# Features by node tile, a deeper pipeline behind layer 1, and sums of layer 2 kept transposed in a four-layer graph network

## Chip, cores and metric

The kernel runs on one core of a Trainium2 chip. The metric is the device time of one execution in microseconds, the median of three runs. The profile is of one more execution of the same program, with a time of its own.

## What is computed

Four graph layers follow each other on 2048 nodes with 512 features and 32768 edges, sorted by destination. Each is a residual with a layer norm:

```python
x = layernorm(x + L0(x))   # h = x @ w.T; out = segment_sum(edge_weight * h[dst], src)
x = layernorm(x + L1(x))   # msg = relu(x[src] + edge_attr_64 @ W_e + b_e); h = (1 + eps) x + segment_sum(msg, dst)
                           # h = silu(bn(h @ W1 + b1)); return silu(bn(h @ W2 + b2))
x = layernorm(x + L2(x))   # below
x = layernorm(x + L3(x))   # layernorm(x @ W_self.T + mean(x[src]) @ W_neigh.T + bias) * gamma + beta
```

bn is a normalisation of each feature over all nodes. Layer 2, for the four blocks of 128 channels (s0 and the three components of s1):

```python
x0, x1 = x[:, :128] @ W_up0, x[:, 128:] by component @ W_up1
w1, w2, w3, w4 = split(mlp(edge_attr_8))              # an MLP of four weights per edge, 4 x 128 values
s0, s1 = x0[src], x1[src];  y0, y1 = edge_attr_4[:, 0], edge_attr_4[:, 1:4]
m0 = [w1 * s0 * y0,  w4 * sum_m(s1_m * y1_m) / sqrt(3)]          # 2 x 128
m1 = [w2 * s0 * y1_m,  w3 * s1_m * y0]   for m in 0..2             # 6 x 128
out = segment_sum([m0, m1], dst) @ [W_out0, W_out1] / 10
```

## The kernel before

Everything is in Bass, each engine with its own instruction stream; semaphores order them. Nodes are in NT = 16 tiles of 128. The edges are laid out in slots of 128 rows (a slot tile), two slot tiles for one group of one node tile: ST = 288 slot tiles for layers 1 to 3 and 272 for layer 0. A pass over edges is a loop of slot tiles: GpSimd gathers the 128 source rows by an indirect DMA into one of eight buffers gath, VectorE or GpSimd makes a 128 x 128 one-hot of destinations, and TensorE multiplies one-hot and messages into a PSUM bank, which VectorE adds to the node tile's rows in acc. x_res holds the features [128, 16, 512], acc the sums, [128, 16 x 1024] in layer 2.

**The start.** SP loads the keys, fills the table slots_by_dst with padding (L319, 11.5 MB), and then stages the edge rows, 16 slot tiles at a time in two halves (stage_edges, stage_rows), which GpSimd scatters into the table with 256 indirect DMAs (L482). ScalarE waits for the fill (s_fill), loads x as one 4 MB DMA (L581), w0 (1 MB) and seven small tensors, waits for x, and then goes through the node tiles: copy0 (a copy of the features), turned0 (the transposed tile out of PSUM), project0 (the projection out of PSUM, stored to projected_0). TensorE transposes (L1036) and multiplies by w0 (L1049). TensorE's counts(1) for VectorE's slot computation stands in the middle of these nodes. Then VectorE and ScalarE make one-hots with which TensorE places the layer 0 slots (place0). Layer 0's gathers stand on GpSimd behind the last scatter.

**Behind layer 1** (`back1` to `up1`). hT holds the second product transposed. ScalarE makes Silu with batch norm for a node tile in four pieces of 128 columns into gath[2..3] (act1, L832); TensorE transposes them into bank 0 or 1 (L1223); VectorE adds them to x_res (L1675) and takes bn_stats (L1677). After all 16 nodes come the 16 aggregates (L1682), one Sqrt on ScalarE (L839), one reciprocal, and for each node two normalisations on VectorE, one into gath[4..5] for TensorE (L1692), one in place (L1695). TensorE transposes the normalised tile (uturn, banks 2 and 3), ScalarE copies it out (keep1, L848), TensorE multiplies by W_up (L1252), ScalarE evacuates it scaled into gath[0..1] (L859), SP stores it to nodes_2 (L414). These gath buffers alternate, so an evacuation waits for the store two nodes earlier. The two last blocks of the edge MLP follow on the same engines, then layer 2's edges.

**Layer 2's edges** (`edges2`). Per slot tile VectorE makes six products of 128 x 128, prod[0..5] (L1713 to L1723), and ScalarE the one-hot scaled by each of the four y, scaled[0..3] (L891). TensorE makes the MLP's last product (L1276, L1277, two passes in fp32r), and sums: one-hot as weights, products as the moving operand (L1292 to L1296, fp32, each matmul two passes in the trace). VectorE adds two banks to acc every second slot tile (L1746), [nodes, 8 x 128 channels]. SP loads the hidden rows of the MLP half by half (stack2, L424).

**Layer 2's nodes** (`copy2`, `turned2n`, `nodes2`). ScalarE copies a node's 1024 sums to dn (L918), TensorE transposes them (L1311), ScalarE evacuates them to dnT in two pieces (L928), TensorE multiplies by W_out (L1326, banks 4 and 5), VectorE adds x_res times a constant (L1761, L1762) into dz, takes statistics (L1547, L1550), ScalarE the root (L706), VectorE the reciprocal (L1555) and the normalisation into x_res (L1562). SP stores it to nodes_3 (L442). GpSimd clears `seen` after the first copy and half of acc after the last (L551).

**Layer 3.** When all stores have landed GpSimd gathers (L495). SP loads w3 (2 MB), bias, gamma and beta behind the stores (L446 to L448); VectorE waits for these four loads (s_dense, L1780) before its first one-hot. During the edges one node tile per turn of 16 slot tiles is multiplied by W_self (own3); the product with W_neigh and the norms follow behind the edges.

## Time and profile before

| | us |
|---|---|
| median of three runs (lowest to highest) | 2714.86 (2705.74 to 2717.33) |
| profiled execution | 2714.32 |
| its span, first to last instruction | 2712.4 |
| TensorE busy | 2373.4 (87%) |
| VectorE busy | 2041.9 (75%) |
| GpSimd busy | 1645.9 (61%) |
| ScalarE busy | 1299.8 (48%) |

Engines in the rows: PE is TensorE, PEld its weight loads (beside PE), DVE VectorE, ACT ScalarE, POOL GpSimd, SP SyncE; a q behind a name is its queue of DMA issues. A row's line number is one of the kernel. Starts and windows are in us from the start of the span. Matmuls are pipelined, so a PE group of n instructions lasts less than n times its mean; a wait in brackets names what ended it.

### The profile page before, as it was taken

What the parts mean: (1) busy time and instruction counts of PE and PEld (TensorE: products, weight loads), DVE (VectorE), ACT (ScalarE), POOL (GpSimd) and SP (SyncE); (2) the same over time, 40 slices, a digit from 0 to 9 for tenths busy, and PEclk for the clock granted to TensorE, in tenths of its full rate; (3) what the DMA queues carried; (4) which work ended last, traced back from release to release, by engine and by line L of the source; (5) the groups of instructions that cost most, each with busy time, mean ns of one, the idle gap of its engine ahead of it and who ended that gap; (6) DMA issues with size and microseconds to landing.
All of it is one profiled execution on the core that took longest, in us unless ns stands there. A gap on an engine that the chain in (4) does not pass through costs nothing.

```text
span 2712.4 us, 49621 instructions
## 1 busy us (share of the span) xinstructions
PE 2373.4 (87%) x9340; PEld 1414.7 (52%) x9340; DVE 2041.9 (75%) x5269; ACT 1299.8 (48%) x3440; POOL 1645.9 (61%) x1731
## 2 busy tenths in 40 slices
PE   1977729999939999989997899999999977999987
PEld 0466614444426666644444677777777773333333
DVE  7599928878779999962105599999999965666648
ACT  1488823333246666551325677777777650101005
POOL 4777777777757666630002577777777616777742
PEclk9999959999969999999997899999999998999999
DMA  9422248888857777760000544544445326777751
GB/s 315 117 61 60 66 151 283 287 288 289 270 168 221 217 217 218 216 116 0 0 0 29 163 146 146 153 142 145 147 147 151 113 77 214 203 204 204 204 113 63
DMA packets 222538, 428.77 MB, mean 158 GB/s; under 512 B 100368, under 2 KB 102032, under 8 KB 222352
## 3 DMA queue, kind: packets, MB, share of 16 engines
q0 software_dynamic: 99072, 308.37, 39.0%
q1 hardware_dynamic: 117184, 109.56, 12.9%
q10 hardware_dynamic: 6224, 10.20, 1.1%
q8 instruction: 21, 0.34, 0.1%
q14 instruction: 37, 0.30, 0.0%
HBM read 363.65 MB, written 62.13 MB: 157 GB/s over the span
## 4 chain that ended last, share of the span: by engine, by line
PE 39%; DVE 20%; issue 11%; DMA 7%; DVEq 4%; ACT 2%; POOL 2%; SPq 0%; POOLq 0%; ACTq 0%
PE bank L1112 8%; PE bank L1118 6%; DMA gath<-nodes,idx 5%; PE bank L1211 4%; PE bank L1198 4%; PE bank L1179 3%; DVE dot L1718 3%; DVE acc L1746 3%; DVE dot L1713 3%; PE bank L1089 2%; DVE msg L1612 2%; DVE prod L1723 2%; PE bank L1292 1%; PE bank L1153 1%; PE bank L1354 1%
## 5 line engine op out<-in xcount | busy, mean ns | idle before, releaser
L495 POOL DMA_INDIRECT gath<-nodes,idx x576 | 563.4, 978 | 232.2 <-issue 133.0
L535 POOL DMA_INDIRECT gath<-nodes,idx x288 | 294.4, 1022 | 214.2 <-PE bank L1296 83.0
L891 ACT ACTIVATE scaled<-wbuf,slot 128x128 f32<-128x128 f32 x1152 | 364.2, 387 | 0.4 <-POOL wbuf L524 0.4
L482 POOL DMA_INDIRECT slots_by_dst<-stage_d,drow x256 | 274.3, 1072 | 115.0 <-issue 74.4
L1118 PE MATMUL bank<-gath,wbuf 128*128 128x512 f32 x576 | 295.6, 619 | 51.5 <-DVE wbuf L1511 27.0
L495 POOL DMA_INDIRECT gath<-projected,idx x272 | 261.4, 961 | 85.6 <-issue 61.2
L1294 PEld LDWEIGHTS bank<-prod,scaled 128*128 128x128 f32 x1728 | 238.4, 192 | 138.8 <-issue 138.8
L1292 PE MATMUL bank<-prod,scaled 128*128 128x512 f32 x576 | 294.6, 593 | 0.0
L1112 PE MATMUL bank<-gath,small 128*128 128x512 f32 x544 | 263.4, 602 | 10.6 <-DVE small L1508 4.4
L1528 DVE TENSOR_TENSOR acc<-acc,bank 128x512 f32 x272 | 186.8, 687 | 94.4 <-PE bank L1112 80.8
L1294 PE MATMUL bank<-prod,scaled 128*128 128x128 f32 x1728 | 239.7, 275 | 0.0
L1179 PE MATMUL bank<-msg,oh 128*128 128x512 f32 x432 | 220.5, 592 | 0.5 <-ACT msg L738 0.5
L1069 PE MATMUL bank<-of_tile,of_lane 128*128 128x272 f32 x1024 | 169.3, 307 | 56.0 <-ACT of_lane L637 55.5
L1118 PEld LDWEIGHTS bank<-gath,wbuf 128*128 128x128 f32 x576 | 96.4, 190 | 220.3 <-issue 191.5
L738 ACT ACTIVATE msg<-msg 128x512 f32<-128x512 f32 x216 | 136.4, 631 | 149.3 <-DVE msg L1612 149.3
L887 ACT ACTIVATE dot<-gath,slot 128x128 f32<-128x128 f32 x288 | 115.1, 400 | 187.0 <-DVE prod L1723 186.5
L1153 PE MATMUL bank<-we_hi,rowT 128*128 128x512 f32 x288 | 195.8, 680 | 9.7 <-DVE msg L1612 8.1
L1612 DVE TENSOR_TENSOR msg<-bank,gath 128x512 f32<-128x512 f32 x288 | 196.1, 681 | 10.5 <-PE bank L1154 7.0
L524 POOL TENSOR_SCALAR wbuf<-iota,slot 128x128 f32<-128x128 f32 x288 | 181.2, 629 | 9.4 <-PE bank L1296 0.2
L1746 DVE TENSOR_TENSOR acc<-acc,bank 128x512 f32 x288 | 183.1, 674 | 3.2 <-PE bank L1296 2.8
L1069 PEld LDWEIGHTS bank<-of_tile,of_lane 128*128 128x128 f32 x1024 | 140.5, 188 | 85.5 <-DVE of_lane L1465 56.5
L1112 PEld LDWEIGHTS bank<-gath,small 128*128 128x128 f32 x544 | 96.2, 191 | 129.9 <-issue 97.1
(244 smaller groups left out, 4902.9 us busy)
## 6 DMA issues: line engine op xcount, KB each, us to landing
acc<-slots_by_dst SPq DMA_DIRECT2D x70, 320.0 KB, 4.7
last_parts<-hidden SPq DMA_DIRECT2D x36, 512.0 KB, 3.9
gath<-nodes,idx POOLq DMA_INDIRECT x864, 3.6
slots_by_dst<-pad_d SPq DMA_DIRECT2D x1, 11520.0 KB, 35.2
hidden<-last_hi SPq DMA_DIRECT2D x72, 128.0 KB
hidden<-last_lo SPq DMA_DIRECT2D x72, 128.0 KB
stage_d<-in_edge_attr SPq DMA_DIRECT2D x32, 256.0 KB
nodes<-gath SPq DMA_DIRECT2D x32, 256.0 KB, 2.0
```

The lines of the kernel that those rows point to most:

```text
L482: pool.indirect_dma_start(slots_d, bass.IndirectOffsetOnAxis(ap=drow[:, h, k:k + 1], axis=0), stage_d[:, h, k, :], None).then_inc(sem(f"s_ ...
L495: pool.indirect_dma_start(gath[k][:, :], None, source, bass.IndirectOffsetOnAxis(ap=idx[:, h, k:k + 1], axis=0))\
L535: pool.indirect_dma_start(gath[k][:, :], None, table[1], bass.IndirectOffsetOnAxis(ap=idx[:, h, k:k + 1], axis=0))\
L891: nc.scalar.activation(scaled[j % 4][:, m, :], oh2[:, k, :], ACT.Copy, scale=y[:, m:m + 1])\
L1069: ins = nc.tensor.matmul(bank[value][:, 0:ST0], of_lane[j % 4][:, value, :], of_tile[j % 4][:, :], start=isinstance(i, int) and i == 0 and ...
L1112: nc.tensor.matmul(bank[j % 4][:, :], oh[:, k, :], gath[k][:, :], start=True, stop=True)\
L1118: nc.tensor.matmul(bank[j // 2 % 4][:, :], oh[:, k, :], gath[k][:, :], start=j % 2 == 0, stop=j % 2 == 1)\
L1179: nc.tensor.matmul(bank[4 + j // 2 % 2][:, :], oh1[:, j % H8, :], msg[j % 4][:, :], start=j % 2 == 0, stop=j % 2 == 1).then_inc(sem("L1_se ...
L1292: nc.tensor.matmul(bank[b][:, :], o[:, 0, :], q[:, 1:5, :], start=first, stop=last)
L1294: nc.tensor.matmul(bank[2 + b][:, P * m:P * m + P], o[:, 1 + m, :], q[:, 0, :], start=first and m == 0, stop=False, skip_group_check=True)
L1612: v.tensor_tensor(msg[j % 4][:, :], bank[j % 4][:, :], gath[k][:, :], ALU.add).then_inc(sem("L1_add"), 1)
L1746: ins = v.tensor_tensor(at, at, bank[2 * part + b][:, :], ALU.add)
```

## The change

Four parts:

- **Features.** ScalarE waits until both halves of the first staged edge rows have landed, loads x node tile by node tile, two ahead and then one in each copy0, and issues the seven small loads after the projection instead of before.
- **Behind layer 1.** Silu is made in place in hT, 16 pieces of 512 columns. The transposes go into four banks, three node tiles ahead of VectorE. One loop does sum, statistics and aggregate of node n, and the normalisation of node n - 5; roots and reciprocals go by four nodes. TensorE, ScalarE do the projection of earlier nodes in the same loop. The normalised copy for TensorE is gone; it transposes out of x_res.
- **Layer 2's sums.** The operands change sides: products are the weights, one-hots move. The sums are kept transposed in acc, so the node stage has no copies, no transposes and no evacuations of them. It has four banks and four dz buffers; the norm's last operation is made by ScalarE with a scale and a shift. GpSimd's memsets wait for L2_acc and for the eighth node's matmuls.
- **Layer 3's weights.** w_self, bias and beta are loaded before layer 2's second turn, w_neigh and gamma once 64 slot tiles of layer 3 are summed; TensorE and GpSimd wait for them behind the edges.

```diff
# start, ScalarE
-            act.wait_ge(sem("s_fill"), 16)
-            load(x_res[:, :, :], a["x"].rearrange("(n p) d -> p n d", p=P), "s_x")
+            for h in range(2):
+                act.wait_ge(sem(f"s_stage_d{h}"), 48)
+            load_x(0, 0)
+            load_x(0, 1)
             load(w0, a["w0"].rearrange("(k p) n -> p k n", p=P), "s_dense")
...
+                act.wait_ge(sem(f"s_x{s}"), turn * 16 + 16)
+                load_x(i, ss + 2)
                 wait(act, sem("L0_tr"), n - 1)
                 nc.scalar.activation(dense0[:, s, :], x_res[:, bass.ds(n, 1), :], ACT.Copy).then_inc(sem("L0_hs"), 1)
# behind layer 1, ScalarE
+            def silu2(piece):
+                c, g = divmod(piece, 4)
+                at = hT[:, g, c * 512:c * 512 + 512]
+                nc.scalar.activation(at, at, ACT.Silu, bias=bshift[:, g:g + 1], scale=bscale[:, g:g + 1]).then_inc(sem("L1_sT"), 1)
...
+            for piece in range(16):
+                silu2(piece)
+            for n in range(4, NT + 6):
+                if n % 4 == 0 and n <= NT:
+                    root1(n // 4 - 1)
+                if 5 <= n < NT + 5:
+                    keep1(n - 5)
+                if n >= 6:
+                    up1(n - 6)
# behind layer 1, TensorE
+            def back1(n):
+                pe.wait_ge(sem("L1_sT"), 4 * (n // 4) + 4)
+                wait(pe, sem("L1_z"), n - 3)
+                for g in range(4):
+                    ins = nc.tensor.transpose(back[n % 4][:, P * g:P * g + P], hT[:, g, n * P:n * P + P], ident[:, :])
...
+            for n in range(3):
+                back1(n)
+            for n in range(NT + 6):
+                if n + 3 < NT:
+                    back1(n + 3)
+                if 5 <= n < NT + 5:
+                    uturn(n - 5)
+                if n >= 6:
+                    up1(n - 6)
# behind layer 1, VectorE
+            for n in range(NT):
+                dve.wait_ge(sem("L1_btr"), n + 1)
+                v.tensor_tensor(x_res[:, n, :], x_res[:, n, :], back[n % 4][:, :], ALU.add).then_inc(sem("L1_z"), 1)
+                dve.wait_ge(sem("L1_z"), n + 1)
+                step(v.bn_stats(nst[:, n, :], x_res[:, n, :]))
+                v.bn_aggr(nmv[:, n, :], nst[:, n, :]).then_inc(sem("L1_mv"), 1)
+                if n % 4 == 0 and n > 0:
+                    inverse1(n // 4 - 1)
+                if n >= 5:
+                    normed1(n - 5)
+            inverse1(NT // 4 - 1)
+            for n in range(NT - 5, NT):
+                normed1(n)
# layer 2's edges, TensorE
-                    nc.tensor.matmul(bank[b][:, :], o[:, 0, :], q[:, 1:5, :], start=first, stop=last)
-                    for m in range(3):
-                        nc.tensor.matmul(bank[2 + b][:, P * m:P * m + P], o[:, 1 + m, :], q[:, 0, :],
-                                         start=first and m == 0, stop=False, skip_group_check=True)
-                    nc.tensor.matmul(bank[2 + b][:, 3 * P:4 * P], oh2[:, j % H8, :], q[:, 5, :], start=False, stop=last,
+                    for c in range(4):
+                        nc.tensor.matmul(bank[b][:, P * c:P * c + P], q[:, 1 + c, :], o[:, 0, :], start=first and c == 0,
+                                         stop=last and c == 3, skip_group_check=True)
+                    nc.tensor.matmul(bank[2 + b][:, 0:3 * P], q[:, 0, :], o[:, 1:4, :], start=first, stop=False,
+                                     skip_group_check=True)
+                    nc.tensor.matmul(bank[2 + b][:, 3 * P:4 * P], q[:, 5, :], oh2[:, j % H8, :], start=False, stop=last,
# layer 2's nodes, TensorE
+            for n in range(NT):
+                s = n % 4
+                wait(pe, sem("L2_nz"), n - 3)
...
+                        ins = nc.tensor.matmul(bank[4 + s][:, P * m:P * m + P], acc[:, at:at + P], wo[:, 2 * min(m, 1) + r, :],
+                                               start=r == 0, stop=r == 1)
# layer 2's nodes, ScalarE
+            def normed2(n):
+                act.wait_ge(sem("L2_sh"), n + 1)
+                nc.scalar.activation(x_res[:, n, :], dz[n % 4], ACT.Identity, bias=sh0[:, n % 4:n % 4 + 1],
+                                     scale=sc0[:, n % 4:n % 4 + 1]).then_inc(sem("x_norm"), 1)
# layer 2's nodes, GpSimd
-            pool.wait_ge(sem("L2_hs"), 1)
+            pool.wait_ge(sem("L2_acc"), NG)
             pool.memset(seen[:, :, :].bitcast(F32), 0.0).then_inc(sem("s_az"), 1)
-            pool.wait_ge(sem("L2_hs"), NT)
+            pool.wait_ge(sem("L2_mm"), NT // 2)
# SP
+            load(w_self, a["w3"].rearrange("(k p) n -> p k n", p=P)[:, 0:4, :], "s_dense")
+            load(bias3, a["bias"], "s_dense")
+            load(beta3, a["beta"], "s_dense")
             with sp.Fori(1, TURNS - 1) as i:
                 stack2(i)
...
+            sp.wait_ge(sem("L3_seg"), 4 * U)
+            load(w_neigh, a["w3"].rearrange("(k p) n -> p k n", p=P)[:, 4:8, :], "s_dense")
+            load(gamma3, a["gamma"], "s_dense")
```

VectorE's part of the node stage (sum2, then shift2 one node later: reciprocal, and shift = -mean x reciprocal) has the form of layer 0's loop (moments0, shift0, L1564 to L1581).

## Rows read from the trace of the kernel before

**Rows 1.** The page: the span.
```profile
span 2712.4 us, 49621 instructions
```

**Rows 2.** Stages: window, length; busy PE PEld DVE ACT POOL; clock; DMA share.
```profile
350.00:395.00 45.00, 0.00 (x0) 0.00 (x0) 3.89 (x10) 5.72 (x5) 32.85 (x36) 0.51 0.49 148
...
1530.00:2174.00 644.00, 642.90 (x3450) 476.11 (x3448) 632.37 (x1716) 452.60 (x1493) 463.87 (x562) 1.00 0.48 142
```

**Rows 3.** Timeline, the fill: start, us, engine, line, tiles, count, wait before.
```profile
43.74 5.13 POOL L482 DMA_INDIRECT slots_by_dst<-stage_d,drow  x1 [0.30 <-issue]
...
49.18 8.36 POOL L482 DMA_INDIRECT slots_by_dst<-stage_d,drow  x1 [0.30 <-issue]
```

**Rows 4.** Chain of waits before the first gathers: start, us, what.
```profile
394.81 2.20 DMA slots_by_dst<-stage_d,drow
```

**Rows 5.** Timeline, layer 2's node stage and the start of layer 3.
```profile
2174.53 1.28 DVE L1746 TENSOR_TENSOR acc<-acc,bank 128x512 f32 x2 [2.18 <-PE bank L1296]
...
2177.05 3.56 PE L1311 MATMUL bank<-ident,dn 128*128 128x128 f32 x16 [2.82 <-ACT dn L918]
...
2207.26 0.29 DVE L1761 SCALAR_TENSOR_TENSOR wbuf<-bank,x_res 128x128 f32<-128x128 f32 x1 [0.25 <-DVE x_res L1562]
...
2208.05 0.69 DVE L1547 BATCH_NORM_STATS2 stats<-wbuf 128x6 f32<-128x512 f32 x1
...
2216.01 6.92 POOL L551 MEMSET acc<- 128x8192 f32 x1 [35.53 <-ACT dn L918]
...
2217.61 5.60 DVE L1562 TENSOR_SCALAR x_res<-wbuf,mv,rstd 128x512 f32 x1
...
2234.57 1.02 POOL L495 DMA_INDIRECT gath<-nodes,idx  x1 [11.63 <-DMA nodes<-x_res]
...
2249.63 0.87 DVE L1511 TENSOR_SCALAR wbuf<-iota,slot 128x128 f32<-128x128 f32 x4 [17.72 <-DMA wbuf<-in_beta]
...
2252.88 0.94 POOL L495 DMA_INDIRECT gath<-nodes,idx  x1 [8.54 <-PE bank L1118]
```

**Rows 6.** One line from 2250 us on: count, ns min/median/max, first and last start.
```profile
L495 POOL DMA_INDIRECT gath<-nodes,idx x280: 940/946/1482, 2252.9 to 2611.2; - x140
```

**Rows 7.** Timeline, behind layer 1: its start.
```profile
1448.31 24.73 ACT L832 ACTIVATE gath<-hT,bshift,bscale 128x128 f32<-128x128 f32 x64
...
1451.17 0.69 DVE L1675 TENSOR_TENSOR x_res<-x_res,bank 128x512 f32<-128x512 f32 x1 [3.37 <-PE bank L1223]
...
1452.71 0.69 DVE L1675 TENSOR_TENSOR x_res<-x_res,bank 128x512 f32<-128x512 f32 x1
```

**Rows 8.** Timeline, behind layer 1: first norm, last evacuation, first gather.
```profile
1477.53 0.55 DVE L1692 TENSOR_SCALAR gath<-x_res,nmv,nstd 128x512 f32<-128x512 f32 x1
...
1504.93 0.60 ACT L859 ACTIVATE gath<-bank 128x512 f32<-128x512 f32 x1 [0.93 <-DMA nodes<-gath]
...
1508.10 0.95 POOL L535 DMA_INDIRECT gath<-nodes,idx  x1 [49.05 <-DMA nodes<-gath]
```

**Rows 9.** Timeline, layer 1: sixteen Silu activations of 512 columns in place.
```profile
1330.69 11.38 ACT L808 ACTIVATE acc<-acc,bshift,bscale 128x512 f32<-128x512 f32 x16
```

**Rows 10.** Timeline, layer 0's norm loop, one turn.
```profile
769.18 0.68 DVE L1566 BATCH_NORM_STATS2 stats<-acc 128x6 f32<-128x512 f32 x1
...
770.40 0.68 DVE L1566 BATCH_NORM_STATS2 stats<-acc 128x6 f32<-128x512 f32 x1
```

**Rows 11.** Timeline, layer 2's sums on TensorE, one slot tile.
```profile
1801.75 0.83 PE L1294 MATMUL bank<-prod,scaled 128*128 128x128 f32 x6
...
1803.11 1.02 PE L1292 MATMUL bank<-prod,scaled 128*128 128x512 f32 x2
```

**Rows 12.** The page, costliest groups: xcount | busy, mean ns | idle before.
```profile
L1294 PEld LDWEIGHTS bank<-prod,scaled 128*128 128x128 f32 x1728 | 238.4, 192 | 138.8 <-issue 138.8
L1292 PE MATMUL bank<-prod,scaled 128*128 128x512 f32 x576 | 294.6, 593 | 0.0
...
L1294 PE MATMUL bank<-prod,scaled 128*128 128x128 f32 x1728 | 239.7, 275 | 0.0
```

More of the change, by code:

```diff
@@ L261, in build @@
         iota_b = iota[:, 0:NT]
+        back = [bank[k] for k in (0, 1, 6, 7)]
         b1, g1, be1 = (bn_in[:, 8 * k:8 * k + 8] for k in range(3))
@@ L624, in project0 @@
                     act.dma_start(proj0[bass.ds(n * P, P), :], dense0[:, 4 + s, :]).then_inc(sem(f"L0_pst{s}"), 16)
-            turns(act, NT // 2, project0)
+            turns(act, NT // 2, project0, last=2)
+            for k in range(2):
+                load(we_f[EA * k:EA * k + EA, :], a["L1_gnn_W_e"], "s_we")
+            load(be[:, :], a["be"], "s_we")
+            load(bn_in[:, :], a["bn"], "s_we")
+            load(eps1[:, :], a["eps"], "s_we")
+            for k in range(2):
+                load(wup[:, k, :], a[f"L2_gnn_W_up{k}"], "s_wup")
             act.wait_ge(sem("s_loc1"), 1)
@@ L1239, in uturn, with up1 @@
                 ins.then_inc(sem("L1_utr"), 1)
+            def up1(n):
+                s = n % 2
+                pe.wait_ge(sem("L1_uT"), n + 1)
+                wait(pe, sem("L1_ub"), n - 1)
+                for m in range(4):
+                    ins = nc.tensor.matmul(bank[4 + s][:, P * m:P * m + P], gath[6 + s][:, P * m:P * m + P],
+                                           wup[:, min(m, 1), :], start=True, stop=True)
+                ins.then_inc(sem("L1_umm"), 1)
             pe.wait_ge(sem("s_wup"), 32)
```

271 lines of the change are left out of this document (75 added, 196 removed).

## The prediction

> **What bounds the kernel now.** I read the span first [rows 1], then the chain of waits, then the busy time of each stage, then the timeline of the few stretches that the change touches. No engine bounds the whole; each stage has its own limit, so a change is worth what it does to the limit of its stage.
>
> Between 350 and 395 us TensorE does nothing (0.00 of 45 us) and VectorE 3.89 us, while GpSimd is busy for 32.85 us and takes most of the rest between two issues [rows 2]: everything waits for GpSimd's 256 scatters of edge rows. Two early ones took 5.13 and 8.36 us [rows 3], against the 0.95 us of an indirect DMA of GpSimd that is not held up (as the gathers below). The chain of waits passes through the last scatter at 394.81 [rows 4], so these two are on the path to the end.
>
> In layer 2's edge loop TensorE is busy for 642.90 of 644 us [rows 2] and bounds it.
>
> Layer 2's node stage begins when the last sum is in acc, at 2174.53 + 1.28 = 2175.8 us. Layer 3's first gather is issued at 2234.57, VectorE then waits 17.72 us for beta and starts at 2249.63, and GpSimd, eight gathers ahead, stands for 8.54 us until 2252.88 [rows 5]. From there on the gathers set the pace: 280 of them, of a median 946 ns each, start between 2252.9 and 2611.2 [rows 6], 1.28 us apart. So what counts in this stage is when the gathers can start and go on.
>
> Behind layer 1, the stage runs from 1448.31 [rows 7] to the first gather of layer 2 at 1508.10 [rows 8]; its second half is paced by the stores of the projected rows: the last evacuation at 1504.93 waited 0.93 us for a store to land [rows 8].
>
> **The change part by part.**
>
> (a) Features by node tile. The one 4 MB load becomes 16 loads of 256 KB, held back until both halves of the first edge rows have landed. Removed is the crowd of descriptors in which scatters 3 and 4 were stuck: at most 5.13 + 8.36 - 2 x 0.95 = 11.6 us [rows 3]. What may stay is the part due to w0 and the first two tiles, 1.5 of the 5 MB of x and w0: 30% of 11.6 is 3.5 us, which leaves 8.1. I take -10 (range -8 to -12), as the waiting scatter's own bytes are few and the queue is now short. Edits at no cost here: TensorE's projection starts earlier; each of its tiles gets one more DMA issue on ScalarE; and seven small loads (weights, biases, eps, wup) now stand behind the projection on ScalarE's queue, ahead of the scaling for the slot tables. At some 0.5 us each that is 4 us, hidden by the 45 us in which TensorE idles for the scatters [rows 2]; without that cover it would cost 4. The new wait of ScalarE for the two halves has only these copies and the projection queued behind it, with the same cover.
>
> (b) Behind layer 1. ScalarE now makes Silu in place, 16 pieces of 512 columns; such pieces took 11.38 / 16 = 0.71 us each [rows 9] instead of 24.73 / 64 = 0.39 us for 128 columns [rows 7]. The first node needs four pieces, 2.8 us, and then what VectorE waited before: its first sum started 1451.17 - 1448.31 = 2.86 us after ScalarE, of which 4 x 0.39 was Silu [rows 7], so 1.3 us. VectorE starts at 1452.5. From there VectorE is the limit: sum and statistics repeat every 1452.71 - 1451.17 = 1.54 us [rows 7], the aggregate adds about 0.18 (an estimate: a third of what a turn of layer 0's norm loop has beside its statistics, 1.22 - 0.68 = 0.54, for three small operations [rows 10]), the one normalisation 0.55 [rows 8] (the second copy goes). 16 x 2.27 = 36.3 us. Four inverses wait for ScalarE's roots, which now stand between its copies and evacuations, and the last is queued behind evacuations that themselves wait for TensorE: I estimate 5 us for the four (1 to 8). VectorE ends at 1493.8. Its last five norms (2.75 us) come after the last inverse, so the norm of node 11 ends at 1491.6; its transposes (0.5) and copy (0.6) come ahead of evacuation 10 on ScalarE, which starts at 1492.7. Six evacuations remain, at no worse than the second half's pace, (1504.93 - 1477.53) / 16 = 1.71 us [rows 8]: the last at 1501.3, the first gather 1508.10 - 1504.93 = 3.17 us later, at 1504.4. That is -4 (range -9, with VectorE's pace alone, to +3, with more waits for roots). TensorE's MLP passes start behind the same evacuation, so layer 2's edges shift with it. GpSimd's memset of acc stands at the start of this stage, ahead of the first normalisation. SP's stores are moved past nothing.
>
> (c) Layer 2's sums. Per slot tile the columns stay 1024 in fp32 (two passes each). Weight loads go from five to six, so twelve passes instead of ten. A pass of 128 columns takes (0.83 - 0.275) / 5 = 0.111 us and a pass of 512 takes 1.02 - 0.593 = 0.427 us [rows 11, 12], so 384 take 0.320. Before: 2 x 0.427 + 8 x 0.111 = 1.742; after: 10 x 0.111 + 2 x 0.320 = 1.750. 288 x 0.008 = +2.3 us. The two added weight loads I cost at nothing: those of the six short passes have a mean of 192 ns [rows 12] and fit into passes 111 ns apart, so they run beside other work. The bound on the other side is a load that nothing hides: 2 x 288 x 0.192 = +111 us. I take the hidden end, since those six passes already have exactly this form; for the range +0 to +6. VectorE's sums keep their shapes.
> The Trainium skill has a rule against this edit (TensorE: Matmul & The Clock Gate, Part 3, The mechanism): a weight load overlaps a matmul in flight only when it goes to other row groups of the array. All loads here fill the whole array; the 0.111 us between short passes speaks against the rule.
>
> (d) Layer 2's nodes. The sums now lie transposed in acc: gone are 16 copies of 1024 columns, 128 transposes and 32 evacuations, and the norm itself moves to ScalarE. VectorE is next in line: per node the two combining operations, 2208.05 - 2207.26 = 0.79 us [rows 5], and statistics, aggregate, inverse and shift, which in the same form in layer 0 repeat every 770.40 - 769.18 = 1.22 us [rows 10]; 16 x 2.01 = 32.2 us. The first waits for node 0's sixteen passes: 1.8 us at 0.111, or 3.56 if the clock has fallen, as for the sixteen at 2177.05 [rows 5]. I take the middle: VectorE starts at 2178.7 and ends at 2210.9. The last norm's root and activation add one more turn, 1.2, and the store with its landing 3.17 - 0.60 = 2.57 [rows 8]: first gather at 2214.7. In the kernel before, the ninth gather at 2252.88 less eight of 1.28 gives an unbroken row of gathers that starts at 2242.6. Since w_self, bias and beta are loaded during the edge loop, VectorE's 17.72 us for beta goes, and nothing holds the gathers up: -28 us. Best end -30. Worst end: the 5.60 us of the normalisation at 2217.61 [rows 5] lies under GpSimd's memset of 6.92 us at 2216.01 [rows 5]; if each of the two memsets (moved to earlier points) held VectorE as long, 11 us would be lost, -17. I take no loss: what was held there is the normalisation from SBUF to SBUF, and that leaves VectorE.
> New waits: VectorE waits for all 16 norms before layer 3's one-hots; behind it stand only these, and the first gather has to be issued and land in the same time.
>
> (e) The moved loads. w_self, bias and beta (1.5 MB) stand on SP ahead of the hidden rows of slot tile 16, some 8 x 2.2 us away: nothing. w_neigh and gamma (1.25 MB) come after slot tile 64 of layer 3, in the stretch that the gathers pace, eight deep; behind them on SP stand only the output stores. +1 us (0 to +5).
>
> Sum: -10 - 4 + 2.3 - 28 + 1 = -38.7. The profiled execution took 2714.32 us, 1.9 more than its span of 2712.4; the median of the runs is 2714.86. Forecast 2714.3 - 38.7 = 2676 us.
>
> **The rivals.**
> 1. The scatters stay stuck: w0 (1 MB) goes out in one piece together with the first tiles. Then (a) gives nothing: 2686. For it: nothing else in the trace separates x from w0; against it: x is four fifths of the bytes and descriptors.
> 2. Layer 2's node stage is bound by TensorE at its low clock: sixteen passes in 3.56 us [rows 5] instead of 2.01 per node, 16 x 1.55 = 25 us less gain: 2701. For it: TensorE has less to do and waits for VectorE's banks. Against it: it has 1.8 us of work in each 2.01.
> 3. Nothing of the last 17.72 us is won, because the one-hots wait for something else: the gathers would start at 2214.7 but break as before, 8.5 us: 2684.
> 4. Slower: the added weight loads of layer 2's sums are exposed, as no pass hides a load whose operand VectorE has just written (weights are now prod, not the scaled one-hots). +111 instead of +2.3: 2785; it decides against the change from (38.7 + 2.3) / 288 = 0.14 us per slot tile. For it: TensorE has no slack there. Against it: 0.111 us per short pass with its own load.
> By the page's rule of (c) the price would be of this kind, the loads being to the same row groups, and the kernel slower; by the trace it gets this small chance.
>
> **How the numbers follow.** Forecast 0.75, rival 1 0.08, rival 2 0.07, rival 3 0.05, rival 4 0.05. The bounds of (a) to (e) sum to 2714.3 - 52 = 2662 and 2714.3 - 11 = 2703; all five at one end is unlikely, and the three executions before spread from 2705.74 to 2717.33, so I take 2658 to 2694, which holds rivals 1 and 3. About 0.5% (13.6 us, 2701.3) is what a measurement of this kernel tells from no change. Faster by more: 0.75 + 0.08 + 0.05 and half of rival 2, less a little for several bad ends together: 0.89. Within it: 0.06. Slower: 0.05.
>
> **What would show it.** (a) No scatter of several us before 60 us; the last scatter some 10 us earlier. (b) First gather of layer 2 some 4 us earlier against the end of layer 1's second product; VectorE without long waits. (c) Pace of a slot tile 2.21 to 2.23 us. (d) 2.0 us per node on VectorE, 39 us from the last sum to layer 3's first gather, no wait for beta. (e) No gap in the gathers around slot tile 64. Wrong would be: TensorE at half clock in the node stage, or a slot tile of 2.3 us and more.

## The result and the profile after

The kernel after takes 2677.64 us (median of 4 runs, 2671.95 to 2678.88), the kernel before beside it 2711.86 us: ratio 0.987, 95% interval 0.9843 to 0.9898. Beside the experiments on another chip it took 2671.13 us against 2710.32, ratio 0.9859 (0.984 to 0.9878). The forecast was 2676 us. The profiled execution of after took 2671.95 us, with a span of 2669.9, 42.5 less than before [rows 1]. The medians fell by less, 34.2 us on the first chip and 39.2 on the second, so what follows divides the difference of one pair of executions.

Here is how the 42.5 us divide, by the starts of the same events in both traces (us). The column of others has the same stretch in the traces of the unchanged kernel after and of its edits below, wherever the edit does not touch the stretch (7 to 12 traces a row):

| from / to | before | after | others | difference | term |
|---|---|---|---|---|---|
| start to the first Silu behind layer 1 | 1448.31 | 1449.11 | 1444.8 to 1448.9 | +0.8 | (a) |
| to layer 2's first gather | 59.79 | 55.11 | 52.7 to 55.5 | -4.7 | (b) |
| to the first edge product | 17.12 | 15.27 | 13.7 to 17.2 | -1.8 | (b) |
| to the last sum | 649.31 | 648.23 | 648.3 to 650.2 | -1.1 | (c) |
| to layer 3's first gather | 60.04 | 37.04 | 37.0 to 37.3 | -23.0 | (d) |
| to its last gather | 376.63 | 367.68 | 365.1 to 368.4 | -9.0 | (d), (e) |
| to the end | 101.2 | 97.5 | 99.6 to 103.1 | -3.8 | none |

The sum is near the forecast, but (a) gave nothing, and other terms gave more than I had put on them. In four rows (the start, the first edge product, the sums and the end) the kernel before lies within the range of the others, so their differences can be chance; the first gather of layer 2 and both rows of layer 3 are clear of it. The rows of after follow in the order of the terms.

(a) The fill, timeline (start, us, engine, line, operation, wait before), GpSimd and VectorE together:
```profile
40.96 1.17 POOL L475 DMA_INDIRECT slots_by_dst<-stage_d,drow  x1 [34.56 <-DMA drow<-row]
...
43.61 4.42 DVE L1359 TENSOR_TENSOR acc<-hi_f,iota 128x4096 f32<-128x4096 f32 x1
43.73 5.13 POOL L475 DMA_INDIRECT slots_by_dst<-stage_d,drow  x1 [0.31 <-issue]
...
48.07 8.69 DVE L1362 TENSOR_TENSOR_SCAN acc<-acc 128x4096 f32<-128x4096 f32 x1
49.17 8.36 POOL L475 DMA_INDIRECT slots_by_dst<-stage_d,drow  x1 [0.30 <-issue]
...
99.38 4.41 POOL L475 DMA_INDIRECT slots_by_dst<-stage_d,drow  x1 [0.30 <-issue]
```
The two slow scatters of [rows 3] are there to the hundredth of a microsecond, though x now comes in small pieces; the last scatter stands at 395.1 us, against 394.81 [rows 4]. What they share is a neighbour on VectorE: the first ends at 48.86, 0.83 us after the comparison of the sort (48.03), the second at 57.53, 0.77 us after the running sum (56.76).

(b) Behind layer 1, timeline of VectorE (sum, statistics, aggregate, norm; a reciprocal of four roots), and the gather:
```profile
1453.30 0.69 DVE L1618 TENSOR_TENSOR x_res<-x_res,bank 128x512 f32<-128x512 f32 x1 [4.71 <-PE bank L1197]
...
1463.83 0.52 DVE L1613 TENSOR_SCALAR x_res<-x_res,nmv,nstd 128x512 f32<-128x512 f32 x1
...
1465.80 0.51 DVE L1613 TENSOR_SCALAR x_res<-x_res,nmv,nstd 128x512 f32<-128x512 f32 x1
...
1490.44 0.18 DVE L1609 RECIPROCAL nstd<-nstd 128x4 f32<-128x4 f32 x1 [3.31 <-ACT nstd L839]
1490.53 2.34 DVE L1613 TENSOR_SCALAR x_res<-x_res,nmv,nstd 128x512 f32<-128x512 f32 x5
...
1504.22 0.95 POOL L528 DMA_INDIRECT gath<-nodes,idx  x1 [44.37 <-DMA nodes<-gath]
```
A node takes VectorE 1465.80 - 1463.83 = 1.97 us; the reciprocals wait for ScalarE (3.31 us for the last).

(c) The page, layer 2's sums: weight load and product of the 128-column passes, then the 384-column ones:
```profile
L1266 PEld LDWEIGHTS bank<-scaled,prod 128*128 128x128 f32 x2304 | 302.0, 191 | 24.9
...
L1266 PE MATMUL bank<-scaled,prod 128*128 128x128 f32 x2304 | 303.8, 275 | 0.0
...
L1268 PE MATMUL bank<-scaled,prod 128*128 128x384 f32 x576 | 233.9, 488 | 0.0
```
The loads are as long as before [rows 12]. Three edge products in a row, one per slot tile, near the start of a turn of sixteen, in the kernel after and then in the kernel before:
```profile
1630.59 0.48 PE L1249 MATMUL bank<-we_hi,last_parts 128*128 128x512 f32 x1
...
1632.81 0.48 PE L1249 MATMUL bank<-we_hi,last_parts 128*128 128x512 f32 x1
...
1635.13 0.50 PE L1249 MATMUL bank<-we_hi,last_parts 128*128 128x512 f32 x1
```
```profile
1636.54 0.48 PE L1276 MATMUL bank<-we_hi,last_parts 128*128 128x512 f32 x1
...
1638.75 0.48 PE L1276 MATMUL bank<-we_hi,last_parts 128*128 128x512 f32 x1
...
1641.29 0.19 PEld L1276 LDWEIGHTS bank<-we_hi,last_parts 128*128 128x128 f32 x1 [0.27 <-DVE prod L1723]
1641.29 0.50 PE L1276 MATMUL bank<-we_hi,last_parts 128*128 128x512 f32 x1
```
The pitch, from one edge product to the next, is 2.22 us (before 2.21). The interval over the second slot tile of a turn is longer, 2.32 us (before 2.54), and in the kernel before its row says why: TensorE waits 0.27 us for VectorE's products.

(d) Layer 2's nodes and layer 3's start, timeline, and below it the busy times of two stretches (length; PE, PEld, DVE, ACT, POOL; granted clock; DMA):
```profile
2167.72 1.28 DVE L1676 TENSOR_TENSOR acc<-acc,bank 128x512 f32 x2 [2.24 <-PE bank L1270]
...
2171.14 0.29 DVE L1687 SCALAR_TENSOR_TENSOR wbuf<-bank,x_res 128x128 f32<-128x128 f32 x1 [2.14 <-PE bank L1284]
...
2183.00 0.69 DVE L1692 BATCH_NORM_STATS2 stats<-wbuf 128x6 f32<-128x512 f32 x1
2183.68 6.93 POOL L544 MEMSET acc<- 128x8192 f32 x1 [11.10 <-PE bank L1284]
...
2184.86 0.69 DVE L1692 BATCH_NORM_STATS2 stats<-wbuf 128x6 f32<-128x512 f32 x1
...
2204.76 1.03 POOL L488 DMA_INDIRECT gath<-nodes,idx  x1 [14.15 <-DMA nodes<-x_res]
```
```profile
2169.00:2200.00 31.00, 28.85 (x256) 28.66 (x256) 27.23 (x91) 15.07 (x29) 10.44 (x2) 1.00 0.30 111
2586.00:2600.00 14.00, 13.62 (x62) 8.86 (x63) 2.70 (x8) 2.79 (x5) 0.27 (x1) 0.88 0.00 0
```
VectorE turns once in 2184.86 - 2183.00 = 1.86 us, also under the memset; TensorE keeps a granted clock of 1.00, 2.4 GHz. The wait for beta of [rows 5] is gone.

(e) Layer 3's gathers, timeline, behind the load of w_neigh:
```profile
2289.32 0.38 SPq L311 DMA_DIRECT2D wbuf<-in_w  x1
...
2300.51 0.94 POOL L488 DMA_INDIRECT gath<-nodes,idx  x1 [1.16 <-PE bank L1094]
2302.21 0.94 POOL L488 DMA_INDIRECT gath<-nodes,idx  x1 [0.77 <-PE bank L1094]
...
2305.20 0.94 POOL L488 DMA_INDIRECT gath<-nodes,idx  x1 [2.04 <-PE bank L1094]
```
Three pauses, 3.97 us in all where 3 x 0.30 is usual: 3.1 us. The kernel before has none there.

### The profile page after: what moved, and what is told of

It is laid out like the page before. It is cut to its first block, busy times and chain, and to the rows that moved or that the text cites. A ratio compares the mean times of both kernels' runs of the same rounds, so it can differ in the third digit from the quotient of the medians.

```text
span 2669.9 us, 49851 instructions
## 1 busy us (share of the span) xinstructions
PE 2346.3 (88%) x9788; PEld 1461.2 (55%) x9788; DVE 2019.8 (76%) x5256; ACT 1268.8 (48%) x3363; POOL 1643.5 (62%) x1731
## 4 chain that ended last, share of the span: by engine, by line
PE 60%; DVE 8%; DMA 8%; issue 4%; ACT 2%; DVEq 2%; POOL 1%; SPq 0%; POOLq 0%; ACTq 0%
PE bank L1266 10%; PE bank L1088 8%; PE bank L1268 7%; PE bank L1094 6%; DMA gath<-nodes,idx 5%; PE bank L1187 4%; PE bank L1174 4%; PE bank L1155 4%; PE bank L1249 3%; PE bank L1250 2%; PE bank L1270 2%; PE bank L1065 2%; DVE msg L1549 2%; PE bank L1129 2%; PE bank L1309 1%
## 5 line engine op out<-in xcount | busy, mean ns | idle before, releaser
L1266 PEld LDWEIGHTS bank<-scaled,prod 128*128 128x128 f32 x2304 | 302.0, 191 | 24.9
L1266 PE MATMUL bank<-scaled,prod 128*128 128x128 f32 x2304 | 303.8, 275 | 0.0
L1268 PE MATMUL bank<-scaled,prod 128*128 128x384 f32 x576 | 233.9, 488 | 0.0
```

The costliest lines, as they stand in the source:

```text
L1266: nc.tensor.matmul(bank[b][:, P * c:P * c + P], q[:, 1 + c, :], o[:, 0, :], start=first and c == 0, stop=last and c == 3, skip_group_check ...
L1268: nc.tensor.matmul(bank[2 + b][:, 0:3 * P], q[:, 0, :], o[:, 1:4, :], start=first, stop=False, skip_group_check=True)
```

## The experiments

Each is an edit to the kernel after. Stages are compared by their length in the trace, since the start of layer 2 alone moves by some 5 us between executions: its first gather came at 1504.22 in the profile above and at 1498.99 in another of the same kernel.

### What holds the scatters: x in one load

```
-            load_x(0, 0)
-            load_x(0, 1)
+            load(x_res[:, :, :], a["x"].rearrange("(n p) d -> p n d", p=P), "s_x")
```


> Edit to the kernel after: the features come in one 4 MB transfer again, issued behind the filling of the slots; the rest stays. Theory A (my forecast's step: scatters 3 and 4 are stuck in the crowd of x's descriptors): with the crowd back the two scatters last at least their 5.13 and 8.36 us and more scatters are slow, and the last scatter comes some 10 us behind the 395.1 us of the kernel after, which is 10 us on the time. Theory B (they wait for VectorE, which at 43.6 and 48.1 us starts two long operations with both inputs in SBUF): the same 5.13 and 8.36 us, last scatter at 394 to 396 us, time within 3 us of the kernel after (2672 to 2679).

The scatters took 5.13 and 8.35 us, at 43.75 and 49.19; the last stood at 394.62 us. Time 2673.68 us, ratio 0.9866 (0.9849 to 0.9882). The last scatter did not move back by 10 us, so theory A falls: the stalls are the same with the crowd of x's descriptors and without it. The projection did run later (the sort's second part, which waits for TensorE, came 7.7 us later), and that too was hidden.

### VectorE's second sort held back

```
             dve.wait_ge(sem("s_rows"), 1)
+            dve.wait_ge(sem("s_scat_d0"), 16 * H8)
             bins(1, 0, loc_f[:, :], bin_s)
```


> Edit to the kernel after: VectorE waits, ahead of the second turn of the sort, until the first eight scatters have landed; nothing else changes, the small loads of x included. Theory B (a scatter that meets a long VectorE operation with two SBUF inputs waits for its end): scatters 3 and 4 last about 1.0 us each, and one scatter each behind the eighth lasts up to 5 and 9 us, beside the comparison (4.4 us) and the running sum (8.7 us); the sum of the stalls is the same, so the last scatter stays at 393 to 396 us and the time within 3 us of the kernel after. Theory A (crowd of descriptors): the stalls stay at 43.7 and 49.2 us, whatever VectorE does.

Timeline, the same stretch:
```profile
54.33 4.43 DVE L1359 TENSOR_TENSOR acc<-hi_f,iota 128x4096 f32<-128x4096 f32 x1
54.44 5.15 POOL L475 DMA_INDIRECT slots_by_dst<-stage_d,drow  x1 [0.30 <-issue]
58.79 8.69 DVE L1362 TENSOR_TENSOR_SCAN acc<-acc 128x4096 f32<-128x4096 f32 x1
59.89 8.36 POOL L475 DMA_INDIRECT slots_by_dst<-stage_d,drow  x1 [0.30 <-issue]
```
The stalls moved with VectorE, by 10.7 us, and kept their length. Scatters 3 and 4 took 0.96 us each; last scatter 394.48, time 2671.41 us. The loads of x and w0 were where they had been. So the scatters wait for VectorE, and not for a load.

### One input of the sort in PSUM

```
-                step(v.tensor_copy(hi_f[:, :], hi_i[:, :]))
+                step(v.tensor_copy(hi_p, hi_i[:, :]))
...
-                step(v.tensor_tensor(is_bin, expand(hi_f[:, :], 1, NT), expand(iota_b, 2, ET), ALU.is_equal))
+                step(v.tensor_tensor(is_bin, expand(hi_p, 1, NT), expand(iota_b, 2, ET), ALU.is_equal))
...
-                step(v.tensor_tensor_scan(count.rearrange("p b t -> p (b t)"), flat, flat, 0.0, ALU.add, ALU.bypass))
+                step(v.tensor_tensor_scan(count.rearrange("p b t -> p (b t)"), flat, hi_p[:, 0:1].broadcast_to([P, NT * ET]), 0.0, ALU.add, ALU.bypass))
...
-                step(v.tensor_tensor(gcmp[turn], expand(gend[:, :], 1, groups), expand(iota[:, 0:groups], 2, NT), ALU.is_le))
+                step(v.tensor_copy(gend_p, gend[:, :]))
+                step(v.tensor_tensor(gcmp[turn], expand(gend_p, 1, groups), expand(iota[:, 0:groups], 2, NT), ALU.is_le))
```
hi_p and gend_p are columns of bank[3], which is free during the sort.

> Edit to the kernel after: in the sort the comparison, the running sum and the comparison of the group ends each read one input from PSUM in place of SBUF; the work is the same. Theory B (the second SBUF input holds the scatter): the scatters at 43.7, 49.2 and 99.4 us, which last 5.13, 8.36 and 4.41 us in the kernel after, last about 1 us each; the last scatter comes 4.2 + 7.4 + 3.4 = 15 us earlier, at about 380 us, and the time falls by 12 to 15 us, to about 2663. Theory B' (any long VectorE operation holds them, whatever its inputs): no change, 395 us. Theory A (crowd of descriptors): no change either.

Timeline:
```profile
44.11 4.42 DVE L1361 TENSOR_TENSOR acc<-bank,iota 128x4096 f32<-128x4096 f32 x1
45.22 0.96 POOL L475 DMA_INDIRECT slots_by_dst<-stage_d,drow  x1 [0.30 <-issue]
46.48 0.96 POOL L475 DMA_INDIRECT slots_by_dst<-stage_d,drow  x1 [0.31 <-issue]
47.74 0.96 POOL L475 DMA_INDIRECT slots_by_dst<-stage_d,drow  x1 [0.30 <-issue]
48.57 8.69 DVE L1364 TENSOR_TENSOR_SCAN acc<-acc,bank 128x4096 f32<-128x4096 f32 x1
49.01 0.95 POOL L475 DMA_INDIRECT slots_by_dst<-stage_d,drow  x1 [0.30 <-issue]
```
The same VectorE operations, as long as before, and the scatters run beside them at 0.96 us. The last scatter came at 379.74, 15.4 us earlier, and the time fell to 2656.05 us, ratio 0.9801 (0.9785 to 0.9818), beside 2671.41 to 2673.68 of the other three versions on that chip (the 2663 expected was reckoned from the 2677.64 of the first chip). Theory B holds, B' and A fall: it is the second input in SBUF. The Trainium skill (SBUF — State Buffer, Who interferes with whom) says that a VectorE instruction with two SBUF inputs contends with a GpSimd instruction that reads SBUF, and that the one issued second blocks until the first ends. The trace agrees: in the kernel after, the scatter of 43.73 was issued 0.12 us behind the comparison and ended 0.83 us after it. Two stalls were left, 2.86 and 2.02 us at 91.25 and 94.41, beside the ranking and halving operations, which still read SBUF twice.

### The long operations in pieces

```
-                step(v.tensor_tensor(is_bin, expand(hi_f[:, :], 1, NT), expand(iota_b, 2, ET), ALU.is_equal))
+                for b in range(NT):
+                    step(v.tensor_tensor(is_bin[:, b:b + 1, :], expand(hi_f[:, :], 1, 1), expand(iota_b[:, b:b + 1], 2, ET), ALU.is_equal))
...
-                step(v.tensor_tensor_scan(count.rearrange("p b t -> p (b t)"), flat, flat, 0.0, ALU.add, ALU.bypass))
+                for b in range(NT):
+                    at = slice(ET * b, ET * b + ET)
+                    step(v.tensor_tensor_scan(counted[:, at], flat[:, at], flat[:, at], counted[:, ET * b - 1:ET * b] if b else 0.0, ALU.add, ALU.bypass))
```
Here counted is count, laid out flat.

> Edit to the kernel after: the comparison (4096 columns) and the running sum (4096 columns) of the sort are each issued as 16 operations of 256 columns. Theories B and B' (the scatter waits for the end of one VectorE operation): no scatter waits for more than one piece of about 0.3 to 0.6 us, so of the 11.6 us at 43.7 and 49.2 us some 8 to 10 are gained, the 4.41 us at 99.4 stays, last scatter at 385 to 388 us, time about 9 us below the kernel after. Theory A: no change, 395 us.

Eight scatters took 1.07 to 1.14 us and seven 1.27, against 0.96: 3 us of stall in place of 11.6, as expected. But the last scatter came at 393.77, 1.3 us earlier in place of the 7 to 10 expected: the pieces are also in the first sort, ahead of the first scatter, and their 30 extra operations put that from 40.96 to 47.58 us. Time 2671.65 us, so the 9 us that I expected did not come. The mechanism is confirmed; the cost of the pieces, some 0.2 us each, I had left out.

### Layer 3's own weights late, and all of them late

```
-            load(w_self, a["w3"].rearrange("(k p) n -> p k n", p=P)[:, 0:4, :], "s_dense")
-            load(bias3, a["bias"], "s_dense")
-            load(beta3, a["beta"], "s_dense")
             with sp.Fori(1, TURNS - 1) as i:
                 stack2(i)
...
+            sp.wait_ge(sem("L2_mm"), NT)
+            load(w_self, a["w3"].rearrange("(k p) n -> p k n", p=P)[:, 0:4, :], "s_dense")
+            load(bias3, a["bias"], "s_dense")
+            load(beta3, a["beta"], "s_dense")
             sp.wait_ge(sem("L3_seg"), 4 * U)
```


> Edit to the kernel after: the half of layer 3's weights for the node's own features, the bias and the beta are loaded behind the last node of layer 2 again, behind its table rows on the queue of SyncE, in place of ahead of layer 2's loop. Theory A (my forecast: of the 28 us of the node stage, part is the wait of VectorE for beta, which held the gathers 8.54 us): the wait comes back, shortened because half of the weights come later still; VectorE idles some 8 to 12 us in layer 3's first turn, the gathers lose 3 to 9 us, the time rises by as much. Theory B (the ring of sixteen gathers covers a load of 1.5 MB): VectorE waits but the gathers keep their 1.25 us, time within 2 us of the kernel after.

VectorE waited 8.65 us for beta, but GpSimd issued its gathers through that wait without a pause, and from first to last gather it took 367.67 us, against 367.68 (365.1 to 368.4 in the others). Time 2673.81 us, beside 2671.59 and 2672.05 of two others on that chip. Theory B, but with eight buffers and not sixteen: in the next run GpSimd stops after the eighth gather.

The second run also takes w_neigh and gamma there, 2.75 MB in all:

> Edit to the kernel after: all of layer 3's weights, bias, gamma and beta (2.75 MB) are loaded behind the last node of layer 2, as in the kernel before. Theory A (what cost 8.54 us of gathers was the size of what VectorE waited for, not only that it came late: with half of it late, no gather was lost): VectorE waits 13 to 18 us for beta, the eight gathers that fit in the buffers are out 10 us after the first, so the gathers stop for 4 to 8 us and the time rises by that. Theory B (the new node stage hides it): VectorE waits under 10 us and no gather is lost.

Timeline, VectorE and GpSimd:
```profile
2204.40 1.02 POOL L488 DMA_INDIRECT gath<-nodes,idx  x1 [14.32 <-DMA nodes<-x_res]
...
2217.90 0.88 DVE L1467 TENSOR_SCALAR wbuf<-iota,slot 128x128 f32<-128x128 f32 x4 [17.04 <-DMA wbuf<-in_beta]
...
2221.12 0.94 POOL L488 DMA_INDIRECT gath<-nodes,idx  x1 [6.95 <-PE bank L1094]
```
The old wait is back (17.04 us, [rows 5] 17.72) and so is the break in the gathers. From first to last gather it took 371.29 us, 3.6 more than in the profile above and not 7, because the pauses at 2300 us are gone: they do belong to the late load of w_neigh. Time 2679.57 us beside 2671.13 of the kernel after, 8.4 more. The gathers account for 3 to 4 of it; in the profiles layer 2 also started 4.9 us later (first gather 1503.86 against 1498.99), which this edit does not touch, and as much is the spread of one kernel. So what ends the break in the gathers is that VectorE waits for half of the load: eight gathers cover 10 us, enough for 1.5 MB and not for 2.75. That this half is loaded early ends the wait for beta itself (8.65 us without it), but adds nothing to the time that I could measure.

### Layer 2's sums: old operands, and more loads

```
-                    for c in range(4):
-                        nc.tensor.matmul(bank[b][:, P * c:P * c + P], q[:, 1 + c, :], o[:, 0, :], start=first and c == 0,
-                                         stop=last and c == 3, skip_group_check=True)
-                    nc.tensor.matmul(bank[2 + b][:, 0:3 * P], q[:, 0, :], o[:, 1:4, :], start=first, stop=False,
-                                     skip_group_check=True)
+                    nc.tensor.matmul(bank[b][:, :], o[:, 0, :], q[:, 1:5, :], start=first, stop=last)
+                    for m in range(3):
+                        nc.tensor.matmul(bank[2 + b][:, P * m:P * m + P], o[:, 1 + m, :], q[:, 0, :],
+                                         start=first and m == 0, stop=False, skip_group_check=True)
```


> Edit to the kernel after: layer 2's sums with their operands as in the kernel before (weight loads three per slot tile fewer), everything else as after; the node stage then reads sums that are not transposed, so the output isn't the reference's. Theory A (my term, passes by column count: 1.742 against 1.750 us a slot tile): the pitch falls from 2.225 to 2.217 us, 288 x 0.008 = 2.3 us less time. Theory B (the exchange also shortens the first interval of each turn, 2.53 against 2.32 us in the two traces): the pitch falls as in A, but sixteen intervals of 2.53 us come back, 3.3 us, and the stretch from the first edge product to the last sum is 1 us longer than in the kernel after. Theory C (weight loads are exposed, 0.19 us each): the stretch falls by 50 us or more.

One product, that is two weight loads, is gone per slot tile, not three loads. The node stage still takes the sums as transposed, so only the time of this kernel is of use.

The pitch between edge products was 2.21 to 2.22 us for most slot tiles (2.22 to 2.23 in the kernel after), and over the second slot tile of most turns it was 2.47 to 2.50 us in place of 2.31 to 2.34 or, in three turns, some 2.41. TensorE waits there for VectorE's products again (0.22 us in one such row, 0.27 in the kernel before). The stretch took 647.70 us against 648.23, and 648.3 to 650.2 in the others. So both effects of theory B are there, 2 to 3 us each, against each other. The 1 us that it expected on top did not come, and the net is too small to tell from chance. Theory C falls. Time 2671.59 us.

The price of loads by themselves, two products (four loads) more per slot tile:
```
-                    nc.tensor.matmul(bank[2 + b][:, 0:3 * P], q[:, 0, :], o[:, 1:4, :], start=first, stop=False,
-                                     skip_group_check=True)
+                    for m in range(3):
+                        nc.tensor.matmul(bank[2 + b][:, P * m:P * m + P], q[:, 0, :], o[:, 1 + m, :], start=first and m == 0,
+                                         stop=False, skip_group_check=True)
```


> Edit to the kernel after: in layer 2's sums the product of 384 columns is issued as three of 128 with the same stationary operand, so each slot tile has two products, that is four weight loads, more, and the same columns; the output is unchanged. Theory A (loads hide behind the passes; a pass goes by its columns, 0.111 us for 128 and 0.325 us for 384): 2 x (3 x 0.111 - 0.325) = 0.016 us a slot tile, 288 of them 5 us, on the time and on the pitch (2.24 us). Theory C (each added load is exposed, 0.19 us): 4 x 0.19 x 288 = 219 us more.

The pitch was 2.25 to 2.26 us in every turn, 0.03 us more, and the longer intervals near the start of a turn are gone: with TensorE this much slower, no wait for VectorE shows any more. The stretch took 653.10 us, 4.87 more than in the kernel after and 2.9 to 4.8 more than in the others. Theory A's 5 us holds, if by two effects against each other where it named one. Taken by the pitch, an added load costs some 7 ns, not 190. (The median, 2671.92 us, hides it under the spread of layer 2's start.)

### The norm back on VectorE

```
-                v.scalar_tensor_tensor(sh0[:, k:k + 1], mv[:, k, 0:1], -1.0, sc0[:, k:k + 1], ALU.mult, ALU.mult)\
-                    .then_inc(sem("L2_sh"), 1)
+                v.tensor_scalar(x_res[:, n, :], dz[k], mv[:, k, 0:1], sc0[:, k:k + 1], ALU.subtract, ALU.mult)\
+                    .then_inc(sem("x_norm"), 1)
```
ScalarE's activation normed2 goes.

> Edit to the kernel after: the last operation of layer 2's normalisation is a subtract and multiply on VectorE again (0.55 us) in place of ScalarE's 0.81 us and VectorE's short shift (0.16 us). Theory A (the stage goes by VectorE's sum): the pace rises from 1.86 to about 2.25 us a node, 16 x 0.4 = 6 us on the time. Theory B (A, and a VectorE operation of this kind can't start under GpSimd's clearing of 8192 columns, as 5.60 us in place of 0.55 in [rows 5]): one of the operations lasts 4 to 7 us more, 10 to 13 us on the time. Theory C (ScalarE or the row transfers set the stage): no change.

Timeline:
```profile
2178.43 7.21 DVE L1696 TENSOR_SCALAR x_res<-wbuf,mv,sc 128x512 f32<-128x512 f32 x1
...
2187.32 0.55 DVE L1696 TENSOR_SCALAR x_res<-wbuf,mv,sc 128x512 f32<-128x512 f32 x1
2189.56 0.55 DVE L1696 TENSOR_SCALAR x_res<-wbuf,mv,sc 128x512 f32<-128x512 f32 x1
```
```profile
2178.43 6.92 POOL L544 MEMSET acc<- 128x8192 f32 x1 [11.10 <-PE bank L1281]
```
One norm waited for the whole memset (2178.43 + 6.92 = 2185.35; the norm ends at 2185.64); the others repeat every 2.24 us. The node stage, last sum to first gather, took 48.51 us against 37.04: 11.5 us, theory B. Time 2680.78 us, 9 above two others on that chip. So 11.5 us of this change's (d) come from taking the norm off VectorE; the held operation alone is 7.21 - 0.55 = 6.7 us long beyond its usual time, the rest is the slower turn.

### Behind layer 1: two banks

```
-        back = [bank[k] for k in (0, 1, 6, 7)]
+        back = [bank[k] for k in (0, 1, 0, 1)]
...
-                wait(pe, sem("L1_z"), n - 3)
+                wait(pe, sem("L1_z"), n - 1)
...
-                if n + 3 < NT:
-                    back1(n + 3)
+                if n + 1 < NT:
+                    back1(n + 1)
```


> Edit to the kernel after: behind layer 1 the transposes use two banks and run one node ahead, in place of four banks and three nodes. Theory A (my forecast: the stage goes by VectorE's 2.0 us a node): VectorE's pace stays within 0.1 us of the kernel after, time 0 to 2 us more. Theory B (the lookahead gives the gain): VectorE waits for a transpose at each node, 0.3 to 0.6 us each, 5 to 9 us on the time.

VectorE's work, first sum to last norm, took 1490.68 - 1451.48 = 39.20 us, in the kernel after 1492.87 - 1453.30 = 39.57. First Silu to first gather: 53.14 us, within the 52.7 to 55.5 of the others. Time 2672.05 us. Theory A: the four banks and the three nodes of lookahead give nothing.

### A version that beats both

```
-                if n % 4 == 0 and n > 0:
+                if n % 4 == 1 and n > 1:
                     inverse1(n // 4 - 1)
```
and the three PSUM operands of the sort.

> A version meant to beat both: the kernel after with the sort's second inputs in PSUM (as in the run on that), and behind layer 1 VectorE takes each reciprocal of four roots one node later, so that ScalarE's root (0.3 us behind its queue) is done when VectorE comes to it. Theory A: three of the four waits for the root (1.21, 1.36 and 0.99 us) vanish, the last (3.3 us) stays; layer 2's first gather 18 us earlier than in the kernel after (1504.2), at about 1486, and the time about 3 us below the 2656 of the PSUM version alone. Theory B (the stage is held by ScalarE's evacuations and the row transfers at its end): no gain beyond the PSUM version.

Behind layer 1 the waits for roots were none, 1.53, none and 2.54 us (1.21, 2.42, 1.01 and 2.54 in the unchanged kernel beside it): two of the three vanished, not all. First Silu to first gather took 50.54 us, against 53.80 beside it and 52.7 to 55.5 in all others. Layer 2's first gather came at 1486.32 us, as expected, but in the PSUM version alone it had come at 1484.14, with its last scatter 2.2 us sooner and 3.9 us less from there to the first Silu. Time 2653.88 us, ratio 0.9788 (0.977 to 0.9806), 17 us below the kernel after on the same chip (2671.13) and 2.2 below the PSUM version, which was timed on another. The 2.2 is within the spread, so the 3 us expected against that version stay unproven in the time; the trace shows 3.3 us for the stage, with 3.1 us less of waits.

### The kernel after once more

> The kernel after, unchanged, beside the other versions on one chip. Both theories: between 2668 and 2679 us, scatters of 5.1 and 8.4 us at 43.7 and 49.2 us. Open is whether the faster clock at its tail (3.2 us, 0.88 granted against 0.66 in the kernel before) belongs to it: if it does, the clock is again near 0.88 in the 14 us behind the last sum; if it is chance, it can be 0.66 as well.

The scatters were the same. From the first pass that sums the neighbour counts to the end, the profiles took 82.67 us (the profile above), 84.3 (this run and five experiments), 85.9 (five more) and 87.2 (the one with the pieces), with the same instructions; the kernel before took 85.85. The time goes with the granted clock of the 15 us around the start of this stretch: 0.89, 0.77, 0.66 and 0.54 in these four groups, and 0.66 in the kernel before. The 14 us from 2586 on of the profile above are in the fence of (d), with 0.88; here are the 15 us from 2625 on of the kernel before:
```profile
2625.00:2640.00 15.00, 14.28 (x55) 10.18 (x56) 2.10 (x6) 1.68 (x3) 0.00 (x0) 0.66 0.00 0
```
So 3.2 of the 42.5 us are the clock of one execution, the fastest of thirteen here, and not the change.

## Why the prediction was right, and where it was wrong

**(a), -10, measured 0: wrong, and for a wrong reason.** The failed step is "removed is the crowd of descriptors in which scatters 3 and 4 were stuck". It was a guess from two events at the same time; I had not looked at what VectorE did under these scatters, though it was in the same timeline. Rival 1 had the right size, 2686, but also laid it to x's companion w0. The same stalls in the kernel after, and VectorE held back with w0's load left in place, settle it: the stall follows VectorE, so rival 1 falls too, though (a) came out at its price. What (a) was meant to win is there, and more: 15.4 us with three operands in PSUM.

**(b), -4, measured -4.7 to the first gather and -6.5 to the first edge product.** Against the other executions it is -4.3 to -7.1 to the first gather; the further 1.8 us can be chance. That VectorE with its waits sets the pace fits both runs: two banks change nothing, and 3.1 us less of waits gave 3.3. Inside it two terms were off and cancelled in part: VectorE's turn was 1.97 us and not 2.27, since an operation starts before the one ahead of it has ended, so that durations may not be added; the four waits for roots were 6.9 us and not 5.

**(c), +2.3, measured -1.1, which can't be told from nothing (before 649.3, the others 648.3 to 650.2).** The pitch rose by 0.01 us, as 1.742 to 1.750 says, and no load is exposed. What I did not have is the interval over the second slot tile of a turn, some 2.53 us before and 2.31 to 2.42 after in most turns, worth 2 to 3 us. In the kernel before TensorE waits in it for VectorE, which is busy for 632.37 of the 644 us [rows 2], so "and bounds it" left out the second limit close behind. Why the wait is shorter with the operands exchanged was not tried. The trace speaks against the rule of the Trainium skill (TensorE: Matmul & The Clock Gate, Part 3, The mechanism) here: with four more loads to the same row groups the pitch grows by 0.03 us.

**(d), -28, measured -31.** From the last sum to the first gather I expected 39 us from the end of the sum, 40.2 from its start; it was 37.04: VectorE started 0.8 us sooner, and its turn was 1.86 us, not 2.01. TensorE stayed at 2.4 GHz (1.00), so rival 2 falls; the one-hots waited only 1.52 us, for ScalarE's idx, and the gathers did not break, so rival 3 falls. That a memset would not hold VectorE, once the norm has left it, was right, and the price of leaving the norm there is now known: 11.5 us for the stage, 6.7 of length for the one held operation. "Since w_self, bias and beta are loaded during the edge loop, VectorE's 17.72 us for beta goes" was right on the wait, but "nothing holds the gathers up" did not need it: with this half late the wait is 8.65 us and the gathers lose nothing. That VectorE waits for half of the load is enough. Early loading without the split was not run.

**(e), +1, measured +3.1, within its bounds, but the step "no gap in the gathers around slot tile 64" failed.** The load, issued at 2289.32, holds the gathers' transfers up some 11 us later. The stretch doesn't show it: 367.68 us is 0.9 less than the unbroken row of 368.6 that I had reckoned for before. The gathers themselves were a little shorter (mean of all 576 of layers 1 and 3 970 ns, before 978 ns), why was not tried, and the stretch varies by 3.3 us between executions.

**The rest**, -3.8, is mostly the clock behind the last sum. Rival 4 falls by both runs on the sums. So in this pair of traces a missing 10 us in (a) and 0.8 at the start were more than made up by 2.5 in (b), 3.4 in (c), 3.0 in (d), 1.9 in (e) and 3.8 behind the last gather. Of these only the 3.0 of (d) is clear of the spread of single executions, and 3.2 of the last 3.8 are the clock. That the median came out within 2 us of the forecast is in good part luck. Two small slips stand in the forecast's sums: the best ends of (a) to (e) add up to -51, not -52, and the middle for VectorE's start in (d) is 2178.5, not 2178.7; neither changes anything here.

## What to carry to other kernels

When an indirect transfer of GpSimd is long, look first at what VectorE runs above it: a long operation with two SBUF inputs held it to its end here, and moving one input to PSUM freed it, with VectorE's operations as long as before. Do not add durations of short VectorE operations; take the distance between two starts of the same line. And when a load delays a stage, ask how much of it the first instruction needs: half of it late may cost nothing.

## What the runs showed that I had not expected

A running sum of 4096 columns held a scatter for 8.36 us in place of 0.96; the same running sum with its unused second input read from PSUM held none. In the other direction, GpSimd's memset of 8192 columns held a VectorE operation from SBUF to SBUF for 6.7 us, while VectorE's operations that read a bank, and its statistics, kept their turn of 1.86 us under it. And the last 85 us, with the same instructions, took from 82.67 to 87.2 us in thirteen executions, in step with the granted clock at their start.
